# A gated recurrence: moving one wait of ScalarE from the tanh to the negation of the state

**Trace summary.** One profiled execution on the slowest core, in us unless ns is written; L12 is line 12 of the kernel. 1 busy time (PEld: TensorE's weight loads), 2 busy tenths in 40 slices (PEclk: granted clock), 3 DMA queues, 4 the chain that ended last, 5 costly groups with the idle time before them and its releaser, 6 DMA issues.

```text
span 921.4 us, 51961 instructions
## 1 busy us (share of the span) xinstructions
PE 797.6 (87%) x20806; PEld 716.7 (78%) x20806; DVE 526.2 (57%) x2720; ACT 407.6 (44%) x2185; POOL 232.4 (25%) x1046
## 2 busy tenths in 40 slices
PE   3888888888888888888888888888888888888887
PEld 2778777777777777787777777777877777777776
DVE  5555555555555555555555555555555555555555
ACT  3444444444444444444444444444444444444443
POOL 3222222222222222222222222222222222222222
PEclk9555555555555555555555555555555555555555
DMA  2000000000000000000000000000000000000000
GB/s 89 3 11 11 11 11 0 11 11 11 11 11 0 11 11 11 11 3 9 11 11 11 11 0 11 11 11 11 6 6 11 11 11 11 0 11 11 11 6 6
DMA packets 10231, 10.26 MB, mean 11 GB/s; under 512 B 1264, under 2 KB 9712, under 8 KB 10224
## 3 DMA queue, kind: packets, MB, share of 16 engines
q1 hardware_dynamic: 9936, 10.10, 3.4%
q10 hardware_dynamic: 288, 0.07, 0.0%
HBM read 5.97 MB, written 4.19 MB: 11 GB/s over the span
## 4 chain that ended last, share of the span: by engine, by line
PE 60%; DVE 16%; ACT 15%; issue 8%; DMA 1%; SPq 0%; POOL 0%; ACTq 0%; POOLq 0%; DVEq 0%
PE bank_r L484 28%; PE bank_z L484 17%; DVE highs L386 15%; PE bank_c L496 14%; ACT bank_mix L299 10%; ACT bank_mix L292 6%; DMA wi<-w_input 1%; DVE wi L371 0%; DVE tops L327 0%; PE bank_c L443 0%; PE bank_r L443 0%; PE bank_z L443 0%; SPq L186 0%; ACT wi L271 0%; SPq L177 0%
## 5 line engine op out<-in xcount | busy, mean ns | idle before, releaser
L484 PEld LDWEIGHTS bank_r<-highs,ws 128*128 128x128 f16 x4096 | 149.7, 106 | 186.2 <-DVE highs L386 186.2
L484 PE MATMUL bank_r<-highs,ws 128*128 128x8 f16 x4096 | 193.2, 171 | 105.8 <-DVE highs L386 98.9
L243 POOL TENSOR_TENSOR unscaled<-carry,shrink 128x16 f32<-128x16 f32 x512 | 112.7, 220 | 579.4 <-DVE carry L388 579.4
L381 DVE TENSOR_TENSOR_SCAN bank_memory<-reset_row,bank_c 128x48 f32<-128x48 f32 x512 | 133.8, 261 | 216.5 <-ACT reset_row L288 216.5
L303 ACT ACTIVATE carry<-carry 128x16 f32<-128x16 f32 x512 | 115.9, 226 | 240.8 <-DVE carry L388 240.8
L386 DVE TENSOR_TENSOR_SCAN highs<-bank_mix,carry 128x48 f16<-128x48 f32 x512 | 131.5, 257 | 151.6 <-ACT bank_mix L299 151.6
L484 PE MATMUL bank_z<-highs,ws 128*128 128x8 f16 x4096 | 181.7, 168 | 0.0
L288 ACT ACTIVATE reset_row<-bank_r 128x16 f32<-128x16 f32 x512 | 97.8, 191 | 131.6 <-PE bank_r L484 121.7
L484 PEld LDWEIGHTS bank_z<-highs,ws 128*128 128x128 f16 x4096 | 148.9, 104 | 0.0
L496 PE MATMUL bank_c<-pairs,ws 128*128 128x16 f16 x2048 | 143.5, 191 | 0.0
L292 ACT ACTIVATE bank_mix<-bank_z 128x16 f32<-128x16 f32 x512 | 86.0, 168 | 127.0 <-PE bank_z L484 127.0
(11 more groups left out here) (72 smaller groups left out, 815.1 us busy)
## 6 DMA issues: line engine op xcount, KB each, us to landing
X<-x SPq DMA_DIRECT2D x33, 128.0 KB, 2.1
y<-X SPq DMA_DIRECT2D x32, 128.0 KB, 1.7
ws<-w_state SPq DMA_DIRECT2D x2, 384.0 KB, 3.7
wi<-w_input SPq DMA_DIRECT2D x2, 384.0 KB, 5.7
bias<-bias ACTq DMA_DIRECT2D x1, 64.0 KB, 4.3
h_sb<-h ACTq DMA_DIRECT2D x1, 8.0 KB, 3.6
```

What stands on the lines that cost most here:

```text
L243: nc.gpsimd.tensor_tensor(unscaled[:, new, :], state(new), state_shrink.broadcast_to([P, G]), ALU.mult).then_inc(unscaled_ready, 1)
L381: nc.vector.tensor_tensor_scan(memory, reset_row[:, :], memory_sums(par, sg), 0.0, ALU.mult, ALU.add).then_inc(memory_ready, 1)
L484: last = nc.tensor.matmul(step_sums(gate, par, sg, o), weights(ws, part, kc, gate, o), half_columns(half, q, kc), start=False, stop=True, ...
```

**Timings so far.**

| what | value |
|---|---|
| median time | 926.51 us |
| the profiled execution's own time, and its span | 923.56 us, 921.4 us |
| PE busy | 797.6 us (87%) |
| DVE busy | 526.2 us (57%) |
| ACT busy | 407.6 us (44%) |
| POOL busy | 232.4 us (25%) |
| shares of the chain that ended last | PE 60%, DVE 16%, ACT 15%, issue 8% |
| L307, copy of the input, x64 | 394 ns each |
| L262, copy of the candidate's sums, x65 | 261 ns each |
| granted TensorE clock, most slices | 5 tenths of full speed |

**Task.**

```python
# x: (8, 512, 256) fp32, h0: (8, 256); y = x + all the states h
def step(h, x_t):
    fused = sigmoid(concatenate([x_t, h], axis=-1) @ w_W + w_b)
    hidden_state, output_state = split(fused, 2, axis=-1)
    memory_state = x_t @ wx_W + wx_b + hidden_state * (h @ wh_W + wh_b)
    h_new = output_state * h + (1.0 - output_state) * tanh(memory_state)
    return (h_new, h_new)
```

**Change tried.** ScalarE no longer waits for `y_ready` ahead of the tanh. It waits for `unscaled_ready` (GpSimd's multiplication, which is the one that reads the state) ahead of the negation, and both copies move from behind the negation to ahead of it. One more memset at the start raises `unscaled_ready` by one, so that the counts shift by one: in step s of a block the negation waits for the multiplication of step s - 1.

```diff
+            nc.gpsimd.memset(unscaled[:, :, :], 0.0).then_inc(unscaled_ready, 1)
...
-                    pool.wait_ge(unscaled_ready, n * BLOCK + (s + 1))
+                    pool.wait_ge(unscaled_ready, n * BLOCK + (s + 2))
...
-                    if s >= 1:
-
-                        act.wait_ge(y_ready, n * BLOCK + s)
                     act.wait_ge(memory_ready, n * BLOCK + (s + 1))
                     nc.scalar.activation(mix_row[:, 1::MIX], memory[:, 2::MEMORY], ACT.Tanh, scale=to_one
                                          ).then_inc(candidate_ready, 1)
 
-                    act.wait_ge(carry_ready, n * BLOCK + (s + 2))
-                    nc.scalar.activation(minus_state(new), state(new), ACT.Copy, scale=-1.0)
+
                     if s == 0:
                         act.wait_ge(x_in, n * 16 + 16)
                     if sg == 0:
...
                     if sg == COPIED_AT:
                         act.wait_ge(candidate_summed, n * 2 + (par + 2))
                         copy_candidate(1 - par)
+
+
+                    act.wait_ge(unscaled_ready, n * BLOCK + (s + 1))
+                    act.wait_ge(carry_ready, n * BLOCK + (s + 2))
+                    nc.scalar.activation(minus_state(new), state(new), ACT.Copy, scale=-1.0)
```

**Forecast.** The prediction took one dependence chain, repeated 512 times, to bound the kernel. It took 480 × 0.064 = 31 us for the wait and about 1 us for the copies off 926.5, giving 895 us, range 891 to 903.

**Outcome.** The kernel now needs 3.4% less time.

The changed kernel takes 894.79 us (median of 4 runs, 894.77 to 894.82) against 926.62 us for the kernel before on the same chip (926.02 to 926.75): a ratio of 0.9658, 95% interval 0.9641 to 0.9675. That is 31.8 us less, or 0.066 us in each of the 480 steps that had the wait ahead of the tanh.

The account below looks back on a forecast made before the run.

Parts of the forecast that it names:

- the ring of dependences: Repeated 512 times: TensorE's state products, two sigmoids, VectorE's memory scan, tanh, highs scan, and TensorE again.
- bound by one chain of dependences: Whole loop: a nanosecond taken from the chain in each step counts 480 to 512 times.
- GpSimd's addition: Ahead of the tanh: the addition's wait never ends last; it ends at 499.45 us, the tanh starts at 499.90.
- the additional wait costs 0.06 to 0.07 us in each of 480 steps: Ahead of the tanh, in 15 of 16 steps: removing it saves 480 × 0.064 = 31 us.
- an extra wait has a price of its own: Ahead of the tanh: the wait itself costs 0.06 to 0.07 us a step, though GpSimd's addition is over.
- the new wait, ahead of the negation of the state, would be free: Ahead of the negation: ScalarE idles 0.47 us for VectorE's carry scan, and the count was reached a microsecond earlier.
- The rival course: Copies or second wait delay the reset sigmoid some 0.1 us in 128 steps, tanh gains nothing: 939 us; slower 0.02.
- idle time hides a wait's price: Gaps beside the chain: anything there counts nothing, so a wait in ScalarE's 0.47 us idle before the negation is free.
- About 1 us from moving ScalarE's two copies ahead of the negation: Between tanh and negation: the copies fit there, gaining perhaps 0.01 us in 128 steps, about 1 us.

**Why the prediction was right, and where its reason was not.**

The main cause of the 31.8 us: in the kernel before, each of 480 steps had two waits ahead of the tanh, and the one that ends last, for the memory scan, stood on a separate semaphore instruction of ScalarE (semaphore 136 on 480 of them in the trace). The scan ended at 499.80 us, the semaphore instruction ran at 499.83, and the tanh started at 499.90, 0.10 us after the scan's end. With a single wait, carried by the tanh itself, it starts 0.04 us after the scan's end in the kernel after (499.91 to 499.95). The medians over all such steps of the two traces are 0.100 us (480) and 0.034 us (512). The difference of 0.066 us lies on the ring of dependences that each step must run through. What shows it is the order of the two waits: with these two written the other way round and nothing else changed the kernel before took 894.14 us instead of 925.62.

Point by point:

- That the kernel is bound by one chain of dependences, so that a delay on it counts in every step: right. A step fell from 1.76 to 1.70 us, while the busy times of TensorE and VectorE moved by less than 2 us over the whole kernel.
- That GpSimd's addition, for which the tanh had the additional wait, was never what held it: right. A wait on a semaphore raised at the start of the kernel, in the place of the one for GpSimd, brought the loss back (931.16 us).
- That the additional wait costs 0.06 to 0.07 us in each of 480 steps, read by comparing the first step of the loop's 16-step body, which lacked the wait, with the second: right in size, 31.8 / 480 = 0.066 us. The control stood in the trace: an unrolled loop with one step built otherwise.
- The step that failed is the reason, that "an extra wait has a price of its own". With the number of waits unchanged and the early one on the separate instruction the kernel took 894.14 us. The price is that of the late wait standing on a separate instruction. That the time came out right all the same was in part luck: the change leaves the tanh one wait only, which must be the late one, so that a price for each wait and a price for the late one on a separate instruction give the same sum. By a price for each wait, exchanging the two waits would have changed nothing, and it brings 31 us.
- That the new wait, ahead of the negation of the state, would be free because ScalarE is idle there: right in the outcome, for another reason. It was not idle time that hid it; in 15 steps of 16 the wait rides on a register instruction (L315, x480), as the kernel before has one ahead of its negation (L302, x480). In the step that is left a separate instruction holds the late wait, the negation starts 0.07 us late (0.70 us after the tanh against 0.63), and only there does slack absorb it, since the reset sigmoid behind it still waits 0.25 us for TensorE. The rival course, in which copies and second wait push that sigmoid late (939 us), did not come about.
- That idle time hides a wait's price did not hold here: the update sigmoid sat idle 0.25 us a step, and with the additional wait moved there, and the late wait for TensorE on the separate instruction, the kernel still took 923.94 us; with the order of those two waits exchanged it took 894.27. In these runs the delay began when the late semaphore came, so the 0.25 us of idle time before that moment did not help; the 0.25 us of slack behind the late negation did.
- About 1 us from moving ScalarE's two copies ahead of the negation: wrong. Moved alone they gave 926.83 us against 926.81, and with only the wait moved the kernel took 894.68 us against 894.79. Behind the negation the copies ended just as the reset sigmoid was due, and held nothing up.

In the trace of the kernel after a tanh, with its own late wait, starts 0.03 to 0.04 us after the scan that released it; in that of the kernel before one behind a separate instruction that held that wait starts 0.10 us after it. Of the 0.10 us, 0.03 lie between the scan's end and the start of the separate instruction and 0.07 between that start and the tanh's. By what mechanism the 0.066 us come about, no run here shows.

**What to carry to other kernels.**

On a ring of short dependent instructions look at which instruction of the trace holds which wait, where the source has two ahead of one instruction. Here the kernel was faster with the one that ends last on the activation itself and the one that is long over on the separate semaphore instruction (894.14 against 925.62 us), and at the negation the early wait cost nothing on a register instruction that stands there anyway (0.64 us from tanh to negation, in both kernels). In these eight traces, wherever two waits stood ahead of an activation and no register instruction between, the wait written first stood on the activation and the one written last on the separate instruction (480 times at the tanh or the update sigmoid, 512 with the constant wait, 32 at the negation, and at two places ahead of the loop), so the order of two lines in the source was worth 31 us of 926. If a loop is unrolled and one of its steps is built differently, compare that step's distances with the others' before anything else.

**What the runs showed of the hardware beside this.**

The granted clock of TensorE made no difference to this kernel. Some runs of the same kernel had a mean granted clock of 1.0, others of 0.51. The kernel with the wait moved alone took 894.44 and 894.55 us in two runs with a mean granted clock of 1.0, and 895.16 and 894.80 us in two with 0.513. One stretch of 200 us of the changed kernel, at a granted clock of 0.50 (length, then busy us of PE, PEld, DVE, ACT and POOL with instructions, granted clock, DMA share, GB/s):

```profile
300.00:500.00 200.00, 183.01 (x4778) 164.55 (x4777) 118.71 (x617) 86.96 (x501) 52.51 (x236) 0.50 0.03 9
```

and of the kernel with the wait moved alone, at 1.00:

```profile
300.00:500.00 200.00, 182.48 (x4767) 163.88 (x4764) 118.39 (x617) 85.81 (x501) 51.65 (x235) 1.00 0.03 9
```

About as many matmuls (4778 and 4767) in about the same busy time. The means of the state's products (8 and 16 columns) and the input's (64 columns) lie between 168 and 239 ns in the profile and differ by at most 1 ns between the two traces, as far as the profile's modelled ends of matmuls tell (L487 into `bank_z` 168 ns in both, the input's products into it 239 ns in both).
